# One kernel of a vision tower: the first stage's last turn in an order of its own

### What is the reference?

```python
keys = x @ Wk; queries = x @ Wq; values = x @ Wv          # x: layernormed tokens
alr = sigmoid(x @ Wlr + blr) * MAX_ALR
def _lmm(Ws, bs, x):
    for i in range(2):
        x = x + silu(x @ Ws[i] + bs[i])
    return x
loss = sum(mean((_lmm(Ws, bs, keys) - values) ** 2, -1) * alr)
gWs, gbs = grad(loss, (Ws, bs))                           # summed over all 16384 tokens
Ws, bs = one AdamW step on (Ws, bs) with (gWs, gbs)
h = h + _lmm(Ws, bs, queries)
h = h + mixture_of_experts(layernorm(h))                  # 16 experts, the best 2 per token
```

### What was edited?

The last of the 8 turns leaves the loops of ScalarE and VectorE (on TensorE it stood outside already), and the pass behind it is merged into it. In this turn, `LAST_ORDER`, the transposes of the turn's own s0 and Z1 go to the banks `tok0`/`tok1` (`S`), s0 while the differences are being formed, Z1 of each chain right behind its `dx`; Z0 is transposed last. Its own gradient products stand in the order g_2, g_1, g_0. The products g_1 of the turn before move: that of c = 0 from ahead of the transpose `t_x(1)` to behind `z_0`, that of c = 1 to behind `kv`. VectorE adds the turn before's products to `grads` behind Z1 of c = 0.

```diff
--- before.py
+++ after.py
@@ -209,8 +209,9 @@
         def turns(eng, turn):
 
             turn(0, Counts(eng, 0), None)
-            with eng.Fori(1, PAIRS, 1) as it:
+            with eng.Fori(1, PAIRS - 1, 1) as it:
                 turn(it, Counts(eng, it), Counts(eng, it, -1))
+            turn(PAIRS - 1, Counts(eng, PAIRS - 1), Counts(eng, PAIRS - 1, -1))
             turn(None, None, Counts(eng, PAIRS, -1))
 
 
@@ -239,6 +240,9 @@
                                     ).then_inc(x_in[half], 16)
 
         per_half = [16 * G * RP, 32 * G * RP]
+
+        def is_last(it):
+            return isinstance(it, int) and it == PAIRS - 1
 
         with nc.Block() as block:
 
@@ -297,14 +301,15 @@
                                 act.wait_ge(m_done, 2)
                             act.copy(H[:, bass.ds(it, 1), c, :], Bk[c][0][:, :]).then_inc(s["Hs"], 1)
                     if kt:
-                        tail_copy("TZ1", Z1T, 1, "Z1T", "g1")
+                        if k:
+                            tail_copy("TZ1", Z1T, 1, "Z1T", "g1")
                         tail_copy("TZ0", Z0T, 0, "Z0T", "g0")
                     if k:
                         for c in range(2):
                             act.wait_ge(s["xc"], k.n[c])
                             act.wait_ge(s["vs"], k.old)
                             act.activation(sq[:, c, :], xc[:, c, :], ACT.Square).then_inc(s["sq"], 1)
-                    if kt:
+                    if k and kt:
                         tail_copy("Ts0", s0T, 0, "s0T", "g1")
                     if k:
                         for c in range(2):
@@ -332,6 +337,12 @@
                         for c in range(2):
                             act.wait_ge(s["X"], k.n[c])
                             act.copy(X[:, bass.ds(it, 1), c, :], xn[:, c, :]).then_inc(s["kept"], 1)
+                    if is_last(it):
+                        for src, dst, name in (("Ts0", s0T, "s0T"), ("TZ1", Z1T, "Z1T")):
+                            for c in range(2):
+                                act.wait_ge(s[src], k.n[c])
+                                act.wait_ge(s["g1"], k.old)
+                                act.copy(dst[:, c, :], S[c][:, :]).then_inc(s[name], 1)
 
                 turns(act, turn)
 
@@ -399,7 +410,7 @@
                         dve.wait_ge(s["g0"], old)
                         dve.wait_ge(s["g2"], old)
                         dve.tensor_tensor(tiles(xt[:, c, :]), tiles(xc[:, c, :]), bc(rstd[:, c, :]), ALU.mult).then_inc(s["xt"], 1)
-                    if kt:
+                    if kt and not is_last(it):
                         tail()
 
                     def slope(c, sl, th, ready, p, q):
@@ -427,6 +438,8 @@
                         dve.wait_ge(s["TZ1"], old)
                         dve.scalar_tensor_tensor(Z1[:, c, :], q1[:, c, :], 1.0, dd[:, c, :], ALU.mult, ALU.mult,
                                                  accum_out=zsum[:, 0, bass.ds(it * 2 + c, 1)]).then_inc(s["Z1"], 1)
+                        if is_last(it) and c == 0:
+                            tail()
                     for c in range(2):
                         dve.wait_ge(s["dx"], n[c])
                         dve.wait_ge(s["TZ0"], old)
@@ -480,7 +493,7 @@
                         last = pe.transpose(Bk[c][bank][:, k * 128:(k + 1) * 128], src[:, c, k * 128:(k + 1) * 128], ident)
                     return last
 
-                def body(it, k, kt, more):
+                def body(it, k, kt, more, ko=None):
 
                     if k:
                         n, old = k.n, k.old
@@ -567,18 +580,45 @@
                                                  start=(c == 0 and b == 0), stop=(c == 1 and b == BLK - 1))
                         last.then_inc(s[name], 1)
 
-                    def g_2(c):
+                    def g_2(c, kt=kt):
                         pe.wait_ge(s["Z1T"], kt.n[c])
                         pe.wait_ge(s["gacc"], kt.one)
                         grad(c, 2, xt, Z1T, "g2", exchanged=c == 1)
 
-                    def g_0(c):
+                    def g_0(c, kt=kt):
                         pe.wait_ge(s["Z0T"], kt.n[c])
                         grad(c, 1, xt, Z0T, "g0", exchanged=c == 1)
 
-                    def g_1(c):
+                    def g_1(c, kt=kt):
                         pe.wait_ge(s["s0T"], kt.n[c])
                         grad(c, 0, s0T, Z1T, "g1")
+
+                    def spare_transposes(c, src):
+                        for b in range(BLK):
+                            last = pe.transpose(S[c][:, b * 128:(b + 1) * 128], src[:, c, b * 128:(b + 1) * 128], ident)
+                        return last
+
+                    def own_s0(c):
+                        pe.wait_ge(s["hT"], n[c])
+                        spare_transposes(c, s0).then_inc(s["Ts0"], 1)
+
+                    def own_z1(c):
+                        pe.wait_ge(s["Z1"], n[c])
+                        pe.wait_ge(s["s0T"], n[c])
+                        spare_transposes(c, Z1).then_inc(s["TZ1"], 1)
+
+                    def own_z0(c):
+                        pe.wait_ge(s["Z0"], n[c])
+                        transposes(c, 0, Z0).then_inc(s["TZ0"], 1)
+
+                    def own_g_2(c):
+                        g_2(c, ko)
+
+                    def own_g_0(c):
+                        g_0(c, ko)
+
+                    def own_g_1(c):
+                        g_1(c, ko)
 
                     def fills():
 
@@ -587,9 +627,10 @@
                             yield from stage1(half)
 
                     fill = fills() if more else iter(())
-                    order = FIRST_ORDER if not kt else ORDER if k else [o for o in ORDER if o[0] in TAIL]
+                    order = FIRST_ORDER if not kt else LAST_ORDER if ko else ORDER
                     steps = dict(t_h=t_h, t_x=t_x, a_=a_, z_0=z_0, z_1=z_1, z_1s=z_1s, kv=kv, dx=dx,
-                                 t_z1=t_z1, t_z0=t_z0, t_s0=t_s0, g_2=g_2, g_0=g_0, g_1=g_1)
+                                 t_z1=t_z1, t_z0=t_z0, t_s0=t_s0, g_2=g_2, g_0=g_0, g_1=g_1,
+                                 own_s0=own_s0, own_z1=own_z1, own_z0=own_z0, own_g_2=own_g_2, own_g_0=own_g_0, own_g_1=own_g_1)
                     for name, c, n_fills in order:
                         steps[name](c)
                         for _ in range(n_fills):
@@ -600,16 +641,19 @@
                 body(0, Counts(pe, 0), None, True)
                 with pe.Fori(1, PAIRS - 1, 1) as it:
                     body(it, Counts(pe, it), Counts(pe, it, -1), True)
-                body(PAIRS - 1, Counts(pe, PAIRS - 1), Counts(pe, PAIRS - 1, -1), False)
-                body(None, None, Counts(pe, PAIRS, -1), False)
-
-
-
-
-TAIL = ("t_z1", "t_z0", "t_s0", "g_2", "g_0", "g_1")
+                body(PAIRS - 1, Counts(pe, PAIRS - 1), Counts(pe, PAIRS - 1, -1), False, Counts(pe, PAIRS, -1))
+
+
+
+
 ORDER = [("t_h", 0, 0), ("t_z1", 0, 0), ("t_h", 1, 0), ("t_z1", 1, 0), ("t_z0", 0, 0), ("g_2", 0, 0), ("t_z0", 1, 0), ("g_2", 1, 0),
          ("g_0", 0, 0), ("t_s0", 0, 0), ("g_0", 1, 0), ("t_s0", 1, 4), ("t_x", 0, 0), ("g_1", 0, 0), ("t_x", 1, 0), ("g_1", 1, 0),
          ("a_", 1, 0), ("z_0", 1, 1), ("z_1", 1, 1), ("z_1s", 0, 0), ("z_1s", 1, 0), ("kv", 1, 5), ("dx", 0, 3), ("dx", 1, 2)]
+LAST_ORDER = [(name, c, 0) for name, c in (
+    ("t_h", 0), ("t_z1", 0), ("t_h", 1), ("t_z1", 1), ("t_z0", 0), ("g_2", 0), ("t_z0", 1), ("g_2", 1), ("g_0", 0), ("t_s0", 0), ("g_0", 1),
+    ("t_s0", 1), ("t_x", 0), ("t_x", 1), ("a_", 1), ("z_0", 1), ("g_1", 0), ("z_1", 1), ("z_1s", 0), ("z_1s", 1), ("kv", 1), ("g_1", 1),
+    ("own_s0", 0), ("own_s0", 1), ("dx", 0), ("own_z1", 0), ("own_g_2", 0), ("dx", 1), ("own_z1", 1), ("own_z0", 0),
+    ("own_g_2", 1), ("own_g_1", 0), ("own_z0", 1), ("own_g_1", 1), ("own_g_0", 0), ("own_g_0", 1))]
 FIRST_ORDER = [("t_h", 0, 0), ("t_h", 1, 7), ("t_x", 0, 0), ("t_x", 1, 1), ("a_", 1, 0), ("z_0", 1, 1), ("z_1", 1, 0), ("z_1s", 0, 0),
                ("z_1s", 1, 0), ("kv", 1, 3), ("dx", 0, 2), ("dx", 1, 2)]
 
```

### What did one profiled run look like?

The page is one execution under the profiler, slowest core; times in us unless marked ns, Lnnn a source line. Parts: engine busy times, 40 slices in busy tenths (PEclk is TensorE's granted clock), DMA queues, the critical chain, the costliest instruction groups (busy, mean ns, idle before and its releaser), DMA issues. The chain is left out here.

```text
span 929.6 us, 16130 instructions
## 1 busy us (share of the span) xinstructions
PE 674.8 (73%) x4427; PEld 446.2 (48%) x4428; DVE 436.7 (47%) x998; ACT 358.1 (39%) x789; POOL 417.6 (45%) x433
## 2 busy tenths in 40 slices
PE   3789999999986988987731387767762687776760
PEld 2224434434442655665530276656652566665660
DVE  1155765665576289998884033323231232332330
ACT  0044435345443455433320154444441354444430
POOL 2000000000000007777777267777777277777774
PEclk9999999999997999999955599899896798899985
DMA  9996778966900662222221345555451433434320
GB/s 179 195 186 111 138 125 143 183 125 123 178 1 1 106 158 79 76 77 76 77 79 65 105 130 161 162 149 164 145 159 47 127 96 94 113 95 111 94 76 6
DMA packets 118036, 104.96 MB, mean 113 GB/s; under 512 B 27390, under 2 KB 111813, under 8 KB 118008
## 3 DMA queue, kind: packets, MB, share of 16 engines
q1 hardware_dynamic: 99400, 74.26, 39.4%
q0 software_dynamic: 17808, 30.19, 9.6%
q10 hardware_dynamic: 800, 0.16, 0.2%
HBM read 70.96 MB, written 35.61 MB: 115 GB/s over the span
## 5 line engine op out<-in xcount | busy, mean ns | idle before, releaser
L1259 POOL DMA_INDIRECT routed_rows<-cx x143 | 139.5, 976 | 62.1 <-issue 39.6
L1263 POOL DMA_INDIRECT out_dram<-cx x143 | 140.4, 982 | 59.0 <-issue 41.1
L711 POOL DMA_INDIRECT routed_rows<-rows x128 | 131.5, 1027 | 76.6 <-issue 74.5
L1378 DVE TENSOR_TENSOR chid<-cgl,ch 128x512 f32<-128x512 f32 (+1 forms) x74 | 49.8, 672 | 193.2 <-ACT cgl L1302 193.0
L1431 PE MATMUL ct<-cst,cx 128*128 128x128 f32 x288 | 50.6, 300 | 121.7 <-DMA cx<-routed_rows 121.4
L702 POOL MEMSET nW<- 128x256 f32 x1 | 0.3, 311 | 304.2 <-POOLq L243 304.2
L449 PE MATMUL tok<-xb,M 128*64 128x512 f32 x512 | 122.9, 615 | 11.9 <-DMA xb<-in_x_dram 11.9
L1450 PE MATMUL cyp<-w3s,chT 128*128 x576 | 93.7, 311 | 10.3 <-issue 6.1
L1302 ACT ACTIVATE cgl<-ch,cx 128x128 f32<-128x128 f32 x288 | 82.3, 368 | 46.5 <-PE ch L1439 46.0
L1431 PEld LDWEIGHTS ct<-cst,cx 128*128 128x128 f32 x288 | 32.8, 148 | 133.7 <-DMA cx<-routed_rows 133.6
L1450 PEld LDWEIGHTS cyp<-w3s,chT 128*128 128x128 f32 x576 | 79.4, 213 | 25.7 <-issue 25.4
(11 more groups left out here) (226 smaller groups left out, 1119.6 us busy)
## 6 DMA issues: line engine op xcount, KB each, us to landing
cx<-routed_rows SPq DMA_DIRECT2D x288, 99.0 KB, 2.0
xb<-in_x_dram SPq DMA_DIRECT2D x32, 576.0 KB, 9.5
xb<-in_x_dram SPq DMA_DIRECT2D x32, 512.0 KB, 9.4
routed_rows<-pad SPq DMA_DIRECT2D x2, 1683.0 KB, 17.5
routed_rows<-cx POOLq DMA_INDIRECT x143
out_dram<-cx POOLq DMA_INDIRECT x143
xb<-in_x_dram SPq DMA_DIRECT2D x32, 64.0 KB, 9.1
w<-in_L_ffn_w_dram SPq DMA_DIRECT2D x4, 512.0 KB, 9.9
```

Of the source, the lines that this page charges most:

```text
L711: pool.indirect_dma_start(out=xs[0], out_offset=bass.IndirectOffsetOnAxis(ap=rows[r][:, t, SLOT:SLOT + 1].bitcast(U32), axis=0), in_=rows[ ...
L1259: pool.indirect_dma_start(out=xs[1], out_offset=bass.IndirectOffsetOnAxis(ap=xt[j][:, t, NEXT:NEXT + 1].bitcast(U32), axis=0), in_=xt[j][: ...
L1263: pool.indirect_dma_start(out=out_rows, out_offset=bass.IndirectOffsetOnAxis(ap=xt[j][:, t, ID:ID + 1].bitcast(U32), axis=0), in_=xt[j][:, ...
L1378: return dve.tensor_tensor(hid[:, k, :].rearrange("p (t h) -> p t h", h=HID)[:, ts, :], gl[:, k, :].rearrange("p (t h) -> p t h", h=HID)[: ...
```

### What were the times without the change?

| | |
|---|---|
| time, median of 3 runs | 932.77 us (932.01 to 932.86) |
| profiled execution, its own time | 931.38 us |
| profiled execution, span | 929.6 us |
| busy: PE, DVE, ACT, POOL | 674.8, 436.7, 358.1, 417.6 us |
| last gradient product's sum added to `grads` | at 309.40 us |
| first instructions of stage B | at 310.04 us |

### Did it help?

New time over old: 0.9953, so close to no change.

| | before | after |
|---|---|---|
| time, median | 932.77 us (930.99 to 933.30, 5 runs) | 928.49 us (927.33 to 929.09, 5 runs) |
| profiled execution, own time / span | 931.38 / 929.6 us | 928.49 / 926.7 us |
| last addition to `grads` | at 309.40 us | at 305.72 us |
| first instructions of stage B | at 310.04 us | at 306.36 us |

The ratio after to before is 0.9953, 95% interval 0.9939 to 0.9967: faster by 4.3 us, with 3.1 to 5.7 us in the interval. In the two profiles stage A ends 3.68 us sooner and the span is 2.9 us shorter; single executions of the kernel before differ by more than that difference (930.99 to 933.30 us).

What follows compares the result with a forecast made beforehand. Stage B waits for the last addition to `grads`, so shortening the path there comes off the whole time. First half 0.7, end 2.2 and a third of 1 us for the clock made 3.2 us: 929.6 us, range 928.0 to 931.7.

Steps and rivals of the forecast that it cites:

- The step on the first half: Last turn up to VectorE's run: second token chain's transpose and copy about 1.1 us sooner, net 0.7 us sooner.
- The addition's 0.35 us in VectorE's run: Last turn's first half: adding the turn before's products to `grads` inside VectorE's run costs 0.35 us.
- The gain at the end: From the start of the last `dx` to the addition: 8.2 us summed against 10.4, 2.2 less.
- The term of the copies: Behind the last Z0: some copies were counted on the path, within the 8.2 us summed.
- The count of four products: Behind the last Z0: four gradient products and one transpose of about 0.7 us each were counted.
- The clock was counted as a third of 1 us: Last `dx`: about 1.0 us if TensorE's clock stays up, a gain of 1 more, of which a third was counted.
- The stall: ScalarE and VectorE running new code outside their loops: two stalls of 2 us, giving 933.9 us; slower had chance 0.06.

### Why was the prediction right, and which steps of it missed?

**The direction and the size held, the size in part by luck.** 929.6 us was forecast, with 928.0 to 931.7 as the range, and 928.49 us measured (ratio 0.9953, 0.9939 to 0.9967). The main cause is the one that the sum rested on: behind the last product `dx`, TensorE had to transpose s0, Z1 and Z0 and to form all gradient products in one queue, and now s0 and the first Z1 are transposed ahead of it, and only the second half of Z0 is left when the last Z0 is ready. From the start of the last `dx` to the last addition to `grads` the kernel before takes 10.43 us, the changed one 6.92. Of these 3.51 us the order makes about 3.0: with `dx` at half clock in both kernels it is 10.43 against 7.41 (the changed kernel with the previous turn's products in their old place), and with idle time filled by matmuls that nothing reads, so that the clock is at full in both, 8.79 or 8.54 against 5.53. The rest is the clock: TensorE's granted clock, 0.50 of full in the kernel before over the whole of the last `dx`, was 0.65 on average in the changed one. s0 carries the larger part of the 3.0: with s0 alone transposed early, the stretch from the first product behind `dx` to the addition fell from 5.72 to 3.86 us, by 1.86; the other 1.16 are Z1's.

**The step on the first half missed.** It said that moving the previous turn's product away from ahead of the second `t_x` brings the copy behind it, and all that follows, 1.1 us forward, and that with the addition in VectorE's run the net is 0.7 us. The copy did come forward, 3.76 us after `xt` before and 2.74 after. VectorE's run, its work almost without gaps up to Z1, did not: it began 8.80 us after `xt` (the normalized tokens) before, 9.10 after. What failed is the assumption, not stated there, that the next matmuls keep their duration. TensorE idles 2.46 us ahead of `t_x`, then its granted clock falls from 1.00 to 0.50, that is from 2.4 to 1.2 GHz. Before, the slow stretch was filled with transposes and the two products, and the 8 wide matmuls (64x512) behind had 1.00 and took 1.95 us; with the products gone they ran at 0.50 and took 3.69 us. With the products put back alone, they took 1.95 us again, the run began 8.80 us after `xt`, and the kernel took 925.79 us against 931.16 in its series (ratio 0.9949, 0.9926 to 0.9973), no slower than with the move. How much of this is the order and how much the moment at which the clock falls is open: the kernel with s0 alone transposed early has the same first half as the changed one, kept the full clock through `t_x`, and its run began 8.17 us after `xt`. The Trainium skill, in "TensorE: Matmul & The Clock Gate", section "Part 1: The HAM clock gate", says that the array's clock is set by how busy it has been recently, with 1.2 GHz as the state after idleness; the trace agrees in that the clock stood at 1.00 in the pause and fell to 0.50 behind it. It also says that the same kernel meets a different number of slow matmuls from run to run; the traces agree, as far as kernels with the same order at this place show it: the kernel before with only its last turn out of the loops had the same pause of 2.46 us ahead of `t_x`, kept 1.00 behind it, and its run began 7.55 us after `xt`.

**The addition's 0.35 us in VectorE's run** was priced about right. VectorE adds the previous turn's products inside this run now, and the stretch from the run's start to the last `dx` went from 11.32 us, with the turn straight and in the old order, to 11.58. Against the 11.51 of the kernel before it hardly shows, since the straight code gives back 0.19 us, which the sum had left out. It also had left out 0.25 us at the head of the turn (8.80 to 8.56 us from the first transpose to `xt`; 8.55 with the straight turn alone). The kernel with the straight turn alone took 932.96 us (ratio 1.0004, 0.9990 to 1.0018), so this is no main cause.

**The gain at the end was summed too small.** 8.2 us were summed for the stretch from the last `dx` to the addition: `dx` and Z0, four products and one transpose of about 0.7 us each, and about 1 us for copies by ScalarE. 7.41 us were measured where `dx` ran at half clock. The term of the copies is the one that failed, since they are not on the path: in the changed kernel's rows TensorE goes from 302.06 to 305.62 us through products and the last transpose without a pause, with the copies beside them. The count of four products was wrong too, since five stand there, but they and the transpose start about 0.6 us apart and not 0.7, so that this made no difference. The clock was counted as a third of 1 us. In the changed kernel's profile `dx` took 1.63 us in place of 2.07, and the stretch 6.92 in place of 7.41: 0.5 us.

**The stall did not come.** The way to the slower side was two stalls of 2 us for code not run before. With the last turn alone taken out of the loops, the head of the turn was 0.25 us shorter and the end of stage A no later (309.10 against 309.40 us).

**The sum came out near by luck.** The 3.2 us of the forecast stood as 0.7 + 2.2 + 0.3; the profiles have 3.68 us at the end of stage A: 0.17 up to the start of the last `dx` (298.97 to 298.80) and 3.51 behind it. The 0.17 are 0.30 us by which the last turn began sooner, 0.24 at its head, and -0.30 and -0.07 in the two stretches that follow. So inside the turn the first half gave nothing where 0.7 was summed, and the end gave 1.0 more than the 2.5 summed for it; the two misses nearly cancel. The span of the profiled executions is 2.9 us shorter and the median time 4.3 us. The point where the last turn begins already differs by almost 4 us between the profiles (`xt` at 276.14 to 279.94 us), so no single 1 us can be told from the times.

### What carries over to other kernels?

What stands behind the last link of a dependence chain is worth moving ahead of it, into banks that nobody uses any more in the last turn: the operands that are ready early (here s0, then Z1) should be in their final layout before the late one (Z0) appears. Where TensorE idles for some microseconds, ask which instructions will meet the half clock behind the pause: here small products met it in one order and wide matmuls in the other, and pulling the products away gave no gain in the first half that the runs show. Where the start of a stretch wanders more than the effect, compare start-to-start stretches inside it, at the same granted clock.

### What did the runs show of the hardware that was not expected?

- A gradient product of 8 matmuls of 64 columns (x16 in its row), with weight loads for 0.55 of its 0.69 us, took 0.69 us at full and 1.12 at half clock, 0.43 more; the 8 matmuls of 64x512 took 1.95 and 3.69 us, 1.74 more. Which kind meets the slow stretch decides its price.
- Matmuls that nobody needs paid off in the kernel before: seven of them in the idle time of one turn brought the kernel before to a ratio of 0.9972 (0.9959 to 0.9986), with the stretch behind the last `dx` 1.64 us shorter. Thirteen were too many, since one 128x512 matmul in f32 took 0.89 us at the full clock, and `dx` came 2.9 us late: the gain was gone (ratio 1.001, 1.000 to 1.002).
- Straight code in place of the loop took 0.25 us off the head of one turn (8.80 to 8.55 us) and 0.19 off the stretch from VectorE's run to the last `dx` (11.51 to 11.32), too little to show in the time.
- A pause of 2.46 us was followed by the half clock on the transposes behind it in the changed kernel, and by the full clock on them in the profiles of two other kernels (the old order with its last turn out of the loops, and s0 alone early). A single profile doesn't tell what such a stretch will cost.
